# Front of the first scan pass: z projection placed among the expert units, softplus tail by halves on VectorE and GpSimd, first drive on VectorE, dt*u transposes in the scan's first slot

**Profile.** How to read it: one execution, slowest core, us unless ns; L and a number is a source line. 1 busy time by engine, 2 the same in 40 slices (tenths; PEclk the granted TensorE clock), 3 DMA queues, 4 the chain that set the end, 5 groups by cost and what they waited for, 6 DMA issues and landing times. The chain is left out here.

```text
span 783.7 us, 15252 instructions
## 1 busy us (share of the span) xinstructions
PE 637.6 (81%) x5408; PEld 498.4 (64%) x5408; DVE 588.9 (75%) x1534; ACT 455.5 (58%) x1120; POOL 437.0 (56%) x369
## 2 busy tenths in 40 slices
PE   6998388877887977877777887989989999898664
PEld 4333155565554755546666776979888888797553
DVE  3422599989999899987998987445767667676756
ACT  2524678988799987996887771353333333333211
POOL 0660499998899989999898963000303213030322
PEclk9999689979999999999899987555555555555555
DMA  9001143323233223331222310000000000000000
GB/s 372 37 0 47 50 118 108 108 68 94 95 107 98 72 82 108 112 96 55 82 95 81 108 68 1 2 3 2 2 3 5 5 3 5 2 6 1 5 5 8
DMA packets 21995, 45.39 MB, mean 58 GB/s; under 512 B 2464, under 2 KB 3616, under 8 KB 21536
## 3 DMA queue, kind: packets, MB, share of 16 engines
q1 hardware_dynamic: 21920, 44.42, 17.4%
HBM read 43.36 MB, written 1.05 MB: 57 GB/s over the span
## 5 line engine op out<-in xcount | busy, mean ns | idle before, releaser
L1144 PE MATMUL PS<-cf,hC 128*128 128x128 f32 x1024 | 150.4, 294 | 20.7 <-POOL hC L1297 13.0
L1144 PEld LDWEIGHTS PS<-cf,hC 128*128 128x128 f32 x1024 | 127.1, 153 | 52.0 <-POOL hC L1297 23.7
L1297 POOL TENSOR_TENSOR hC<-p,Crow 128x1024 f32<-128x1024 f32 x46 | 108.7, 2363 | 23.8 <-DVE p L1338 23.8
L1338 DVE TENSOR_TENSOR_SCAN p<-PS,mid 128x1024 f32<-128x1024 f32 x45 | 102.8, 2286 | 17.1 <-ACT PS L1221 12.4
L1083 PEld LDWEIGHTS PS<-hp,Wh 128*128 128x128 bf16 x2540 | 85.9, 106 | 43.1 <-DVE hp L1790 39.0
L1083 PE MATMUL PS<-hp,Wh 128*128 128x8 f16 x2540 | 93.2, 170 | 24.2 <-DVE hp L1790 21.7
L1267 POOL TENSOR_TENSOR mid<-dtu,Brow 128x1024 f32<-128x1024 f32 x45 | 106.2, 2362 | 11.4 <-DVE dtu L560 11.0
L1754 ACT ACTIVATE gt<-PS 128x32 f32<-128x32 f32 x128 | 25.2, 197 | 131.8 <-PE PS L1083 122.8
L1221 ACT ACTIVATE PS<-dt,Aneg 128x512 f32<-128x512 f32 x134 | 86.7, 680 | 20.2 <-DVE p L1338 12.1
L1338 DVE TENSOR_TENSOR_SCAN p<-mid,PS 128x1024 f32<-128x1024 f32 x41 | 93.1, 2272 | 0.8 <-ACT mid L1221 0.4
L1236 ACT ACTIVATE p<-dtuT,p 128x256 f32<-128x256 f32 x184 | 79.4, 497 | 0.0
(11 more groups left out here) (326 smaller groups left out, 1323.7 us busy)
## 6 DMA issues: line engine op xcount, KB each, us to landing
Crow<-rows_bc SPq DMA_DIRECT2D x68, 256.0 KB, 3.2
Brow<-rows_bc SPq DMA_DIRECT2D x67, 256.0 KB, 3.4
p<-pack SPq DMA_DIRECT2D x1, 4133.0 KB, 16.0
cb<-conb SPq DMA_DIRECT2D x1, 1184.0 KB, 18.4
p<-pack SPq DMA_DIRECT2D x1, 1024.0 KB, 6.8
p<-pack SPq DMA_DIRECT2D x1, 528.5 KB, 3.8
rows_bc<-dtr SPq DMA_DIRECT2D x4, 128.0 KB, 3.2
y<-res SPq DMA_DIRECT2D x8, 64.0 KB, 1.6
```

The costliest lines, as they stand in the source:

```text
L1144: mm = eng.matmul(PS[:, YB[q], at:at + 128], hC[g % RING][:, h, (2 * q + b) * 128:(2 * q + b + 1) * 128], ident, start=(n == 0 and at == 0 ...
L1297: eng.tensor_tensor(hC[g % RING], hst[g % RING], Crow[:, j % CROWS, :].unsqueeze(1).to_broadcast([128, 2, HALF]), ALU.mult)\
L1338: eng.tensor_tensor_scan(flat(hst[g % RING]), a, b, 0.0, ALU.mult, ALU.add).then_inc(s_h, 1)
```

**Old kernel.**

| what | value |
|---|---|
| time, median of 3 | 783.05 us (782.55 to 783.14) |
| profiled execution: its own time | 785.76 us |
| profiled execution: span | 783.7 us |
| busy: PE, VectorE (DVE), ScalarE (ACT), GpSimd (POOL) | 637.6, 588.9, 455.5, 437.0 us |
| mean granted TensorE clock | 0.763 of full speed |
| share of the chain that ended last: PE, DVE, ACT | 23%, 8%, 4% |

**Reference program.**

```python
# x: (8, 128, 128); the expert block first
routed = jnp.einsum('ne,enc->nc', combine, y)
return ((shared + routed) / (N_SHARED + K)).reshape(Bb, Tt, C)

def _mamba(x, Win, convw, convb, Wx, Wdt, bdt, Alog, Dp, Wout):
    u, z = jnp.split(jnp.einsum('bld,ed->ble', x, Win), 2, axis=-1)
    ...                                    # uc: causal convolution over 4 tokens
    uc = _silu(uc)
    x_dbl = jnp.einsum('bld,ed->ble', uc, Wx)
    dt = jax.nn.softplus(jnp.einsum('blr,dr->bld', x_dbl[..., :DT_RANK], Wdt) + bdt)
    Bv, Cv = x_dbl[..., DT_RANK:DT_RANK + D_STATE], x_dbl[..., DT_RANK + D_STATE:]
    A = -jnp.exp(Alog)
    def step(h, ins):
        dt_t, B_t, C_t, u_t = ins
        h = jnp.exp(dt_t[..., None] * A) * h + (dt_t * u_t)[..., None] * B_t[:, None, :]
        return (h, jnp.einsum('bdn,bn->bd', h, C_t))
    ...
    y = ys.transpose(1, 0, 2) + uc * Dp
    return jnp.einsum('bld,ed->ble', y * _silu(z), Wout)
```

**Change tried.** In the first pass only: (1) the slots run inside the expert units are 18 and not 16, so that both halves of the z projection (slots 15 and 17) stand in unit 18, and slot 16's and slot 17's VectorE work comes before `done(1)`; (2) the table load of ScalarE comes at slot 18, followed by both exponentials and at once both logarithms; (3) the four ScalarE passes that formed -((1+e)-1) are one VectorE instruction per half, and the subtraction from e is done by GpSimd per half; (4) the sum, dt and dt*u are computed by halves on VectorE, with own semaphores for each half, so that the first decay waits for the first half of dt only; (5) drive 0 is a VectorE instruction, and GpSimd starts with drive 1; (6) the transposes of dt*u and their copies on ScalarE, before slots 27 and 28 ahead of the scan, are put in the scan's slot 0, in banks of y. The rest of the scan, its passes and all that follows stay.

```diff
-                elif m in (27, 28):
+                elif m in (27, 28) and cf:
                     q = m - 27
                     if q == 0:
...
                     eng.activation(th_[:, h, :], X, ACT.Tanh, scale=0.5).then_inc(f_tz, 1)
-                    if cf == 0 and h:
-                        eng.preload_act_table_set("natural_log_exp_and_others")
                 elif m in (11, 20):
                     which = (m - 11) // 9
...
-                elif m in (27, 28):
+                elif m in (27, 28) and cf:
                     q = m - 27
                     eng.wait_ge(f_dt_t, 2 * cf + q + 1)
...
                     eng.activation(spv[:, h, :], X, ACT.Relu, bias=col("bdt", d, h)).then_inc(f_spv, 1)
-                if m in (17, 18):
-                    h = m - 17
+                if cf == 0 and m == 18:
+                    eng.preload_act_table_set("natural_log_exp_and_others")
+                for h in range(2) if cf == 0 and m == 18 else (m - 17,) if cf and m in (17, 18) else ():
                     eng.wait_ge(f_abs, 2 * cf + h + 1)
                     eng.activation(spe[:, h, :], spl[:, h, :], ACT.Exp, scale=-1.0).then_inc(f_e, 1)
...
                 eng.preload_act_table_set("natural_log_exp_and_others")
             if cf is None and m == 10:
                 eng.preload_act_table_set("exp_and_others")
-            if cf is not None and m == 19:
+            if cf and m == 19:
                 for h in range(2):
                     eng.wait_ge(f_e, 2 * cf + h + 1)
-                    pos(eng, f_dt, cf)
+                    eng.wait_ge(f_dt, cf)
                     eng.activation(spq[:, h, :], spe[:, h, :], ACT.Identity, bias=eps[:, 2:3]).then_inc(f_q, 1)
                 for h in range(2):
-                    eng.wait_ge(f_q, 4 * cf + h + 1)
+                    eng.wait_ge(f_q, 4 * (cf - 1) + h + 1)
                     eng.activation(spq[:, h, :], spq[:, h, :], ACT.Identity, scale=-1.0, bias=eps[:, 2:3])\
                        .then_inc(f_q, 1)
-            if cf is not None and m in (20, 21):
-                h = m - 20
+            for h in (0, 1) if cf == 0 and m == 19 else (m - 20,) if cf and m in (20, 21) else ():
                 eng.wait_ge(f_e, 2 * cf + 2)
                 eng.activation(spl[:, h, :], spe[:, h, :], ACT.Ln, bias=eps[:, 2:3]).then_inc(f_ln, 1)
             if cf == 3 and m == 26:
...
                                       ALU.mult).then_inc(f_grow, 1)
                     eng.wait_ge(f_grow, 1)
                 eng.memset(firsts(dt_[:, par, :, :], cf), FAR).then_inc(f_far, 1)
+        def first_q(eng):
+            for h in range(2):
+                eng.wait_ge(f_e, h + 1)
+                eng.tensor_scalar(spq[:, h, :], spe[:, h, :], 1.0, 1.0, ALU.add, ALU.subtract).then_inc(f_q0, 1)
+        def first_rest(eng):
+            for h in range(2):
+                eng.wait_ge(f_q0, h + 1)
+                eng.tensor_tensor(spq[:, h, :], spe[:, h, :], spq[:, h, :], ALU.subtract).then_inc(f_rest0, 1)
+        def first_steps(eng):
+            eng.wait_ge(f_spv, 2)
+            for h in range(2):
+                eng.wait_ge(f_ln, h + 1)
+                eng.tensor_tensor(spl[:, h, :], spv[:, h, :], spl[:, h, :], ALU.add).then_inc(f_sum0, 1)
+            for h in range(2):
+                eng.wait_ge(f_sum0, h + 1)
+                eng.wait_ge(f_rest0, h + 1)
+                eng.tensor_tensor(dt_[:, 0, h, :], spl[:, h, :], spq[:, h, :], ALU.add).then_inc((f_dt0, f_dt)[h], 1)
+                eng.wait_ge((f_dt0, f_dt)[h], 1)
+                eng.tensor_tensor(dtu[:, 0, h, :], uc[:, 0, h, :], dt_[:, 0, h, :], ALU.mult)\
+                   .then_inc((f_dtu0, f_dtu)[h], 1)
+                eng.wait_ge((f_dtu0, f_dtu)[h], 1)
+                eng.memset(firsts(dt_[:, 0, :, :], 0)[:, h, :], FAR).then_inc((f_far0, f_far)[h], 1)
+        def turn_first(eng):
+            eng.wait_ge(f_dtu, 1)
+            for q in range(2):
+                eng.wait_ge((f_z, f_part)[q], (2, 3)[q])
+                for b in range(2):
+                    for h in range(2):
+                        at = b * DI + h * 128
+                        mm = eng.transpose(PS[:, YB[q], at:at + 128],
+                                           dtu[:, 0, h, (2 * q + b) * 128:(2 * q + b + 1) * 128], ident)
+                mm.then_inc(f_dt_t, 1)
+        def copy_first(eng):
+            for q in range(2):
+                eng.wait_ge(f_dt_t, q + 1)
+                eng.activation(dtuT[:, 2 * q:2 * q + 2, :], PS[:, YB[q], :].rearrange("p (b i) -> p b i", i=DI),
+                               ACT.Copy).then_inc(f_dT, 1)
         def gated(eng, c):
...
                                              ALU.mult).then_inc(f_z, 1)
-                if cf == 0:
-                    steps(eng, m, cf)
             if stage_b == 7:
...
         SIDE_FROM = last[0] + 2
-        PER_UNIT, EARLY = 3, 16
+        PER_UNIT, EARLY = 3, 18
...
+                    first_rest(eng)
                 eng.wait_ge(m_in, th + 1)
                 eng.tensor_copy(uin[0][:, th * HB:(th + 1) * HB, DC - 1:],
...
                     done(0)
-                if j == last[1]:
-                    done(1)
-                moe_side(side_dve, eng, j)
+                if j < last[1]:
+                    moe_side(side_dve, eng, j)
+            side_dve(eng, 18, -1)
+            done(1)
+            first_q(eng)
+            first_steps(eng)
...
             else:
-                eng.wait_ge(s_dbu, driven.index(g) + 1)
+                drives_done(eng, driven.index(g) + 1)
+        def drives_done(eng, n):
+            if n == 1:
+                eng.wait_ge(s_first, 1)
+            elif n > 1:
+                eng.wait_ge(s_dbu, n - 1)
         def flat(ap):
             return ap.rearrange("p h t -> p (h t)")
...
                         eng.wait_ge(f_z, 2 * c + 2)
+                        if c == 0:
+                            eng.wait_ge(f_dT, 2)
                     product_done(eng, g)
                     for q in range(2):
...
                         add_u(c, m - 26)
+                    if g == 0:
+                        turn_first(eng)
                     side_pe(eng, m, c)
                     if c == 3:
...
                     if n == 0:
-                        eng.wait_ge(f_far, c + 1)
+                        eng.wait_ge(*((f_far0, 1) if g + h == 0 else (f_far, c + 1)))
                     pos(eng, s_h, g - 2 if g in turned else g - 1)
                     eng.activation(dBu[g % RING][:, h, :] if g in turned else PS[:, AB[g % 2] + h, :],
...
                         eng.wait_ge(m_rev, 2)
-                    if n < 2:
+                    if n < 2 or j == 0:
                         eng.wait_ge(f_dT, 2 * c + 2)
                         eng.wait_ge(f_bT, c + 1)
...
                             decay(g + 1, h)
+                    if g == 0:
+                        copy_first(eng)
                     if g + 3 in turned:
                         scale_b(g + 3)
...
-                drive(0)
                 drive(1)
                 for g in range(ALL):
...
+                eng.wait_ge(b_in[0], 16)
+                eng.tensor_tensor(dBu[0], dtu[:, 0, :, :], Brow[:, 0, :].unsqueeze(1).to_broadcast([128, 2, HALF]),
+                                  ALU.mult).then_inc(s_first, 1)
                 for g in range(ALL):
                     c, m = divmod(g, NS)
                     scan(g)
```

More of the change, by code:

```diff
@@ L274, in build @@
         f_rest, f_max = sem("front_rest"), sem("front_max")
+        f_q0, f_rest0, f_sum0, f_dt0, f_dtu0, f_far0 = (
+            sem("front_first_" + n) for n in ("q", "rest", "sum", "dt", "dtu", "far"))
         f_bt, f_bT, f_dt_t, f_dT = (sem("front_" + n) for n in ("b_turned", "b_tokens", "dtu_turned", "dtu_tokens"))
@@ L347, in side_pe @@
                         pos(eng, k_rstd, 2 * (cf - 2))
-                        eng.wait_ge(f_dT, 2 * cf)
+                        pos(eng, f_dT, 2 * cf if cf > 1 else 0)
                         eng.wait_ge(m_in if d else m_rev, 2)
@@ L547, in steps @@
             if m == 22:
-                eng.wait_ge(f_q, 4 * cf + 4)
+                eng.wait_ge(f_q, 4 * cf)
                 eng.tensor_tensor(spq[:, :, :], spe[:, :, :], spq[:, :, :], ALU.add).then_inc(f_rest, 1)
@@ L554, in steps @@
             elif m == 24:
-                eng.wait_ge(f_max, cf + 1)
-                eng.wait_ge(f_rest, cf + 1)
+                eng.wait_ge(f_max, cf)
+                eng.wait_ge(f_rest, cf)
                 eng.tensor_tensor(dt_[:, par, :, :], spl[:, :, :], spq[:, :, :], ALU.add).then_inc(f_dt, 1)
@@ L951, in build @@
         s_edge, s_carry, s_dr = sem("scan_edge"), sem("scan_carry"), sem("scan_drive")
+        s_first = sem("scan_first_drive")
         s_st, s_tu = sem("scan_staged"), sem("scan_turned")
@@ L1103, in fetch @@
                         i = driven.index(g)
-                        pos(eng, s_dbu, i - BROWS + 1)
+                        drives_done(eng, i - BROWS + 1)
```

**Effect.** Run time stayed within half a per cent, down by 0.33%.

The changed kernel took 781.67 us (median of 12, 779.87 to 783.97) beside 783.61 us of the kernel before (median of 12, 781.93 to 786.73): a ratio of 0.9967, 95% interval 0.9952 to 0.9983, which is 2.6 us faster with 1.3 to 3.8 as bounds. The forecast was 774.8 us, 8.2 us faster.

A forecast was written before the change was run, and what follows sets the result against it. One serial chain, from last expert output through dt*u and transposes to the first decay, was taken to bound the kernel; 8.5 us off the first scan less 0.3 for copies gave 783.05 - 8.2 = 774.8 us, range 771.8 to 778.8.

The forecast's parts named there:

- the 8.5 us of its first scan: Start of the first scan: forecast at 83.8 us instead of 92.30, so 8.5 us earlier.
- The expert units, the table load and the exponentials: Ahead of the scan: last expert unit ends near 76.9 us, table load about 2.4 us earlier, exponentials end at 76.7.
- Eight half instructions on VectorE at 0.65 us each, with GpSimd's two hidden behind them: From 76.9 us: eight halves at 0.65 us and two memsets of 0.1 complete dt*u at about 82.3, not 87.47.
- The first scan at 83.8 us: After dt*u at 82.3 us, VectorE's drive adds 1.25; the first scan starts at 83.8 instead of 92.30.
- the drive's 1.25: Between dt*u and the first scan: VectorE's drive adds 1.25 us, with second decay half and transposes beside it.
- What the first scan gains carries to the end, and GpSimd has as much lead as before: Behind the first scan: VectorE busy 16.70 of 17.70 us, so gain carries; drive 1 ready before scan 0 ends.
- The full slots behind carry the gain: Later scan slots: VectorE is busy 141.02 of 150 us, so the first scan's gain should carry to the end.
- The 0.3 us taken off for the copies in slot 0: Slot 0 of the scan: moved copies cost ScalarE 1.2 us, of which 0.3 us is taken off the gain.
- The rival that the forecast named, a lower clock of TensorE in the scan: 150 us of scan: clock falls from 0.94 to 0.66, time about 793 us; chance of slower 0.03.

**Why the prediction was wrong.**

The direction and the place were right, the size was not: 8.2 us were forecast and 2.6 measured (ratio 0.9967, 0.9952 to 0.9983; a repeat gave 0.9962, 0.9946 to 0.9978). Of the 5.6 us that are missing, 1.7 were missing at the first scan, since instructions on VectorE and GpSimd that both read two operands from SBUF held each other up. Another 1.7 were gone by the start of the LSTM, since the forecast took it that the rest of the kernel starts from the first scan. The pace is set instead by a chain that it did not follow: drive 0, the load of a row of B into the buffer that drive 0 frees, drive 2, and then product 0 and drive 3 on GpSimd, up to scan 3. The second of these is the main cause, as it decides what any gain ahead of the scan is worth: with the subtractions taken off GpSimd, dt*u came 1.07 us earlier but scan 7 only 0.3 and the last scan 0.1, and with a third buffer for rows of B alone, scan 7 came 0.9 us earlier. No run has both. A further 1.0 us was lost in the recurrent stage, and 1.5 lie between the spans of the two traces and the times; neither is explained. These four add up to 5.9 and not to 5.6, as the forecast had taken 0.3 off the 8.5 us of its first scan.

**The expert units, the table load and the exponentials: right.** The forecast put the end of the last expert output near 76.9 us and that of the exponentials at 76.7. The trace has 76.83 and 76.67, and the logarithms end at 78.03, where 78.1 was said.

**Eight half instructions on VectorE at 0.65 us each, with GpSimd's two hidden behind them: wrong.** dt*u was complete at 84.12 us and not at 82.3. The first two halves, with one operand each, took 0.75 us together, and a half with two operands takes 0.69 where VectorE works alone, but the two half sums took 3.32 us together beside GpSimd's two half subtractions, and the first half of dt 1.09 beside GpSimd's copy. With the subtractions put on VectorE itself the two sums took 1.28 us, dt*u was complete 1.07 us earlier, and the kernel took 777.98 us, most of it gained behind the scan (below). So GpSimd's halves were not hidden, they stood in the way: both engines were reading two operands from SBUF. Without GpSimd's work beside them, sums of 1.28 us and a dt half of 0.69 would have put dt*u at about 81.7 us by this trace's own numbers (an estimate), so the contention is the whole of the miss in this step. The Trainium skill, page "SBUF — State Buffer", section "Who interferes with whom", says that a VectorE instruction with two SBUF inputs contends with a GpSimd instruction that reads SBUF, and that one of at most one SBUF input, outside VectorE's two-port modes, does not. By that rule, the trace agrees: the scan and GpSimd's product, where the scan reads one operand from PSUM, keep their 2.29 and 2.35 us side by side, while drive 1 took 3.39 us beside VectorE's drive 0 and 2.33 us without it. The forecast gave this no price.

**The first scan at 83.8 us: 85.49.** It gained 6.8 us and not 8.5. The difference is the step above: dt*u came 1.8 us late, and from there to the scan it took 1.37 us where 1.5 were allowed. The terms that the forecast names, 82.3 and the drive's 1.25, add up to 83.55; 0.25 of its 83.8 has no term.

**What the first scan gains carries to the end, and GpSimd has as much lead as before: wrong.** The forecast went by VectorE's busy share behind the first scan, 16.70 of 17.70 us. In the changed kernel the same stretch reads 14.43:

```profile
85.49:103.19 17.70, 12.88 (x53) 8.51 (x52) 14.43 (x9) 11.68 (x21) 16.28 (x8) 0.72 0.41 124
```

Of the 6.8 us, 4.5 were left at scan 3 and 5.0 from scan 7 on. Drive 1 was ready before scan 0 ended (87.59 and 87.78 us), as forecast, but drive 2 waited 1.42 us for its row, whose load could be issued only at 85.41 us when drive 0 had ended, and scan 2 then waited 1.47 us for drive 2. In the kernel before ScalarE released the first scan 2.4 us after drive 0 had ended; in the changed kernel the scan starts 0.1 us behind it, so this lead was spent. Three variants show it, each the changed kernel with one edit. With the transposes and copies put back ahead of the first decays, the first scan came 2.2 us later, at 87.70, but scans 7 to 101 only 0.2 us later and the last one 0.3, and the time was 781.14 us: so moving them out of the first chain was worth next to nothing to the kernel. With drive 0 back on GpSimd, scans 3 and 7 both came 1.1 us later, since drive 0 ended that much later. With a third row buffer and nothing else, the wait was gone, scan 3 came 1.5 us and scans 7 and 64 0.9 us earlier. Its time was 778.73 us, but 1.0 us of that gain stands behind the scan, where TensorE was granted a higher clock (below). So the 5.0 us of the scan are made of dt*u 3.35 us earlier (84.12 for 87.47), 1.1 us by the quicker drive 0, and 0.5 us regained in slots 3 to 7. The traces place most of the 0.5: in the kernel before, GpSimd's drive ahead of scan 7 waited for its row of B, and in the changed one it did not.

```profile
110.16 2.37 POOL L1267 TENSOR_TENSOR mid<-dtu,Brow 128x1024 f32<-128x1024 f32 x1 [0.45 <-DMA Brow<-rows_bc]
```

With the subtractions on VectorE and with the third buffer that wait came back, 0.67 and 0.54 us, and what they had gained at scan 3 shrank by about as much; why the row comes late there is not shown. How the 3.35 us of dt*u divide among the z projection, the table load and the fewer ScalarE passes, no run separates.

**The full slots behind carry the gain: right.** Scans 7 to 127 kept 4.9 to 5.2 us.

**The 0.3 us taken off for the copies in slot 0: no such cost is seen.** The first two scans ran back to back (4.50 us), scan 2 waited for GpSimd and not for ScalarE, and with the copies out of slot 0 scan 3 came 0.2 us earlier and scan 7 0.2 later.

**No cost behind the scan, on which the forecast has no term: wrong by about 1 us.** The recurrent stage, from the first to the last LSTM step, took 270.48 and 270.63 us in two traces of the kernel before and 271.55 and 271.74 in two of the changed one, though its instructions are the same. The difference sits in a few of the 128 steps. One of them is step 116, which took 1.91 us before and 2.27 after. VectorE's row in the kernel before, and then in the changed one:

```profile
734.72 0.17 DVE L1790 TENSOR_TENSOR hp<-oo,tc 128x8 f16<-128x8 f32 x1 [0.16 <-ACT tc L1761]
```

```profile
730.52 0.17 DVE L1852 TENSOR_TENSOR hp<-oo,tc 128x8 f16<-128x8 f32 x1 [0.51 <-ACT tc L1823]
```

The instruction stood 0.35 us longer, though the tanh that it waits for took no longer. The longer steps go with the program and not with the time at which the stage begins. Steps 1, 36, 46, 76, 116 and 126 are longer than before, by 0.13 to 0.35 us, in both traces of the changed kernel, with the transposes put back and with the third buffer, whose LSTM starts between 478.40 and 480.97 us. These four traces have the same numbers of instructions, 1540 on VectorE and 370 on GpSimd. With drive 0 back on GpSimd (1539 and 371) and with the subtractions on VectorE (1542 and 368) the steps that differ from those before are in part others and by other amounts, and the stage took 271.50 and 269.58 us. Why a step takes longer in one program than in another stays open.

**The stretch from the last scan to the LSTM** took the same in both kernels, 7.3 us in two traces each, at a granted clock of 0.57 to 0.59 of full speed. It is not always so: with drive 0 back on GpSimd, with the subtractions on VectorE and with the third buffer it took 6.2 us for the same work at 0.73. So 1.0 us of what these variants show in the time is not what their edit did to the scan, and what decides the clock there is not shown.

**The rest, from 4.1 us in the spans to 2.6 in the times, is not explained.** Both profiled executions of the kernel before were 2.1 and 2.4 us above their kernel's median, those of the changed kernel 0.1 and 1.3 us. Two traces of the kernel before differ by 1.4 us from slot 10 of the scan on, where the granted clock was 1.00 in one and 0.89 in the other; no trace shows an execution of the kernel before near its median. The times go with the mean granted clock of the execution. On the chip of the repeat the kernel before took 785.5 us in the mean of 17 executions with a mean granted clock below 0.768 and 783.1 in that of 12 above it, and the changed kernel 781.6 (4) and 780.3 (6): at a like clock the difference is 3.9 and 2.7 us. Both traces of the kernel before are of the slower kind (0.763).

The rival that the forecast named, a lower clock of TensorE in the scan, did not come: the granted clock of the 150 us of scan from 103.2 us on was 0.94, as before.

**What to carry to other kernels.**

A gain at the first stage of a pipeline is worth what is left at the slot where the pipeline is full; follow each engine's chain of the first few slots, with the buffer that each load waits for, before counting it. Where the first scan has been waiting for one engine, look for the next chain just behind it: here it was 2.4 us away, and 2.2 us of work moved out of the first chain bought next to nothing. Work given to GpSimd in parallel with VectorE is not free where both read two operands from SBUF: two half sums cost 3.32 us beside it and 1.28 alone. And a variant's time does not price its edit where other stretches move with it: 1.0 us between the scan and the LSTM came and went with the granted clock.

**What the runs showed of the hardware.**

- VectorE and GpSimd, both with two f32 operands in SBUF: VectorE's 128x512 half sums took 3.32 us for two instead of 1.28, GpSimd's 128x1024 drive 3.39 instead of 2.33.
- The granted clock of the same work moves with small shifts ahead of it: 0.57 and 0.73 of full speed from the last scan to the LSTM in two variants whose last scans start within 0.1 us of each other, and 7.30 and 6.25 us for it.
- A stage of unchanged instructions, 270 us long, repeated within 0.2 us for each kernel and differed by 1.1 us between the two. The same steps were longer in four traces, of three kernels with equal instruction counts, wherever the stage began.
